# Causal attention of a decoder layer: units and P*V products placed after single score banks, with three maximum units ahead

## What was changed

The unit of the schedule becomes one score bank (36 steps a group) in place of two (18 steps). Units of the next group run three ahead instead of one. The two halves of a full unit stand after two successive score banks, the half in the upper rows of the array first. The two halves of a P*V quad stand after successive score banks; no step holds two. The turn of the maxima comes after bank 31, and all rows of Q are copied inside the group on ScalarE, after banks 31 and 32. VectorE takes one maximum of the next group before the row copies and two after them. The warm-up products ahead of a group's first unit are four in place of two, and they wait for the maximum that frees their bank. In the last but one group, twelve stand in place of two.

```diff
--- before.py
+++ after.py
@@ -1502,7 +1502,7 @@
         full = [("full", t, s) for t in range(TB, NK) for s in range(2)]
         high = [("q3", 1, 0), ("q3", 1, 1), ("q2", 1, 0), ("q2", 1, 1), ("q1", 1, None)]
         UNITS = low + full + high
-        NU, AHEAD = len(UNITS), 1
+        NU, AHEAD = len(UNITS), 3
         FIRST_FULL, FIRST_HIGH = len(low), len(low) + len(full)
 
         QUADS = [("k0", 0), ("k1", 0), ("k2", 0), (0, 1), (1, 1), (2, 1), (3, 1), ("k0", 1), ("k1", 1), ("k2", 1)]
@@ -1525,13 +1525,10 @@
 
 
 
-        NS = NB_ // 2
-        UNITS_AT = {0: (1,), 2: (2, 3), 3: (4,), 4: (5,), 5: (6,), 6: (7,), 7: (8, 9), 8: (10,), 9: (11,), 10: (12,), 11: (13,), 12: (14, 15), 13: (16,),
-                    14: (17,), 17: (18,)}
-
-        TURN_AT, ROWS_AT = 16, (33, 1)
-        PV_AT = [(3, 4), (5, 6), (6,), (8, 8), (9, 10), (11, 12), (13, 14), (16, 17), (18, 19), (19,)]
-        O_AT = (15, 5)
+        UNIT_AT = {3: 3, 4: 4, **{FIRST_FULL + n: 6 + 2 * n for n in range(8)}, 13: 22, 14: 23, 15: 25, 16: 26, 17: 28, 18: 30, 19: 33, 20: 35}
+        TURN_AT, ROWS_AT = 31, (31, 32)
+        PV_AT = [(8, 9), (12, 13), (14,), (17, 18), (19, 20), (23, 24), (27, 28), (34, 35), (38, 39), (40,)]
+        O_AT = (14, 5)
 
         SE = self.steps("a_e", [f"e{b}" for b in range(NB_)])
         SC = self.steps("a_c", [f"c{u}" for u in range(NU)])
@@ -1662,10 +1659,13 @@
                 e.sem_inc(self.SR.sem, 1)
                 tile = lambda t: slice(t * P, (t + 1) * P)
                 rows_of = lambda r2: slice(HALF * r2, HALF * r2 + HALF)
-                def unit_start(m, u):
+                def unit_start(m, u, spare=None):
 
                     n = n_half * (m // 2 + 1)
                     if u == 0:
+                        if spare is not None:
+                            e.wait_ge(VC.sem, VC.at(f"c{NU - 2}", m - 1))
+                            warm(4, spare)
                         e.wait_ge(s_k[0][m % 2], n)
                         e.wait_ge(s_q[0][m % 2], n)
                         if m >= 2:
@@ -1692,7 +1692,7 @@
                     kind, t, s = UNITS[u]
                     q = m % 2
                     last = e.matmul(PS[:, ring(g, slot) + r2, :], Q[q][rows_of(r2), s, tile(t)], K[q][rows_of(r2), s, 0:BLK], start=True, stop=True)
-                    if r2 == 1:
+                    if r2 == 0:
                         last.then_inc(SC.sem, 1)
                 def unit_diagonal(m, u, g, slot):
 
@@ -1709,22 +1709,22 @@
                         return e.matmul(cols, self.ident2[R, part, :], self.maskq2[R, part, :].unsqueeze(1).broadcast_to((HALF, n, P)), start=False, stop=part == 1)
                     quarters = [x.rearrange("p (c n) -> p c n", n=P) for x in bank]
                     if kind == "q3":
-                        for r2 in (0, 1):
+                        for r2 in (1, 0):
                             scores(r2, 0, s, TB * h + 3, 4 * P)
                         cols = [x[:, 3:4, :] for x in quarters]
                     elif kind == "q2":
-                        for r2 in (0, 1):
+                        for r2 in (1, 0):
                             scores(r2, 0, s, TB * h + 2, 3 * P)
-                        for r2 in (0, 1):
+                        for r2 in (1, 0):
                             scores(r2, 3 * P, s, TB * h, P)
                         cols = [x[:, 2:4, :] for x in quarters]
                     else:
                         for s in range(2):
-                            for r2 in (0, 1):
+                            for r2 in (1, 0):
                                 scores(r2, 2 * P * s, s, TB * h + 1, 2 * P)
                         cols = [x[:, 1:4:2, :] for x in quarters]
                     for part in range(2):
-                        for r2 in (0, 1):
+                        for r2 in (1, 0):
                             last = mask(r2, part, cols[r2])
                     last.then_inc(SC.sem, 1)
                 def turn(m, g, slot):
@@ -1821,36 +1821,35 @@
                 e.wait_ge(self.FV.sem, self.FV.at("klo", NB - 1))
                 e.wait_ge(self.FA.sem, self.FA.at("v", NB - 1))
                 warm(4, 7)
-                turn(0, -1, NU - AHEAD + 1)
                 for u in range(AHEAD):
                     unit_start(1, u)
                     unit_diagonal(1, u, -1, NU - AHEAD + u + (u > 0))
+                    if u == 0:
+                        turn(0, -1, NU - AHEAD + 1)
                 for g in range(NG - 1):
-                    for c in range(NS):
-                        scores(g, 2 * c)
-                        scores(g, 2 * c + 1)
-                        for n in UNITS_AT.get(c, ()):
+                    for b in range(NB_):
+                        scores(g, b)
+                        for n, at in UNIT_AT.items():
                             m, u, slot = g + 1 + n // NU, n % NU, n - AHEAD + (n > NU)
-                            if m < NG:
-                                unit_start(m, u)
-                                if u == 0:
-                                    warm(2, ring(g, slot))
+                            if m < NG and b == at:
+                                unit_start(m, u, ring(g, slot))
                                 if UNITS[u][0] == "full":
-                                    for r2 in (0, 1):
-                                        unit_full(m, u, r2, g, slot)
+                                    unit_full(m, u, 1, g, slot)
                                 else:
                                     unit_diagonal(m, u, g, slot)
-                            else:
+                            elif m < NG and b == at + 1 and UNITS[u][0] == "full":
+                                unit_full(m, u, 0, g, slot)
+                        if b == TURN_AT and g + 1 < NG:
+                            turn(g + 1, g, NU - AHEAD + 1)
+                        if g + 2 == NG and b in (UNIT_AT[18], UNIT_AT[19], UNIT_AT[20]):
+                            if b == UNIT_AT[18]:
                                 e.wait_ge(VC.sem, VC.at(f"c{NU - 2}", g + 1))
-                                warm(2, ring(g, NU - AHEAD))
-                        if c == TURN_AT:
-                            turn(g + 1, g, NU - AHEAD + 1)
+                            warm(4, ring(g, NU - AHEAD))
                         for k in range(NQD):
-                            for half, at in enumerate(PV_AT[k]):
-                                if at == c:
-                                    pv(g, k, half)
-                                elif g and at == c + NS:
-                                    pv(g - 1, k, half)
+                            if b in PV_AT[k]:
+                                pv(g, k, PV_AT[k].index(b))
+                            if g and b + NB_ in PV_AT[k]:
+                                pv(g - 1, k, PV_AT[k].index(b + NB_))
                 def quad_scores(k):
                     for b in banks_of(k):
                         scores(NG - 1, b)
@@ -1860,7 +1859,7 @@
 
                 quad_scores(0)
                 for k in range(NQD):
-                    if PV_AT[k][0] >= NS:
+                    if PV_AT[k][0] >= NB_:
                         quad_sums(NG - 2, k)
                 quad_scores(1)
                 e.wait_ge(s_r, n_r)
@@ -1919,6 +1918,7 @@
                     self.f_hi(e, m, 1, TF)
                     self.f_values_copy(e, m, AF)
                 row_half(0, 0)
+                row_half(0, 1)
                 e.wait_ge(self.s_st, 16 * 4 * NB)
                 for g in range(NG - 1):
                     for b, (k, j) in enumerate(BANKS):
@@ -1930,10 +1930,8 @@
                             sums_out(g, 0)
                         if g and b == O_AT[1]:
                             sums_out(g - 1, 1)
-                        if b == ROWS_AT[1]:
-                            row_half(g, 1)
-                        if b == ROWS_AT[0]:
-                            row_half(g + 1, 0)
+                        if b in ROWS_AT:
+                            row_half(g + 1, ROWS_AT.index(b))
                         if g + 2 == NG and b in (25, 28):
                             self.weights_hi(e, 0, (b - 25) // 3)
                 def last_exps(k):
@@ -1948,7 +1946,6 @@
                         e.wait_ge(SE.sem, SE.at(f"e{b}", NG - 1))
                         e.activation(last_buf[k][:, j, :], PS[:, bank_of(NG - 1, b), :], ACT.Exp).then_inc(A.sem, 1)
                 last_exps(0)
-                row_half(NG - 1, 1)
                 sums_out(NG - 2, 1)
                 last_exps(1)
                 last_exps(2)
@@ -1997,10 +1994,10 @@
                     e.tensor_copy(part_cols(0), nm[:, :, :, :]).then_inc(VP.sem, 1)
                     e.wait_ge(VP.sem, VP.at("hi", m))
                     e.tensor_tensor(part_cols(1), nm[:, :, :, :], part_cols(0).bitcast(F32), ALU.subtract).then_inc(VP.sem, 1)
-                def row_half(m, h):
-                    if h == 0:
```

(15 more changed lines are left out.)

## The program it belongs to

```python
def reference(x, ...):
    ...
    def _block_fwd(x, ...):
        ...
        q = (h @ Wq + bq).reshape(B, S, H, hd).transpose(0, 2, 1, 3)
        k = (h @ Wk + bk).reshape(B, S, H, hd).transpose(0, 2, 1, 3)
        v = (h @ Wv + bv).reshape(B, S, H, hd).transpose(0, 2, 1, 3)
        scores = jnp.einsum('bhqd,bhkd->bhqk', q, k) / hd ** 0.5
        causal = jnp.tril(jnp.ones((S, S), dtype=bool))
        scores = jnp.where(causal, scores, -jnp.inf)
        attn = jax.nn.softmax(scores, axis=-1)
        o = jnp.einsum('bhqk,bhkd->bhqd', attn, v).transpose(0, 2, 1, 3).reshape(B, S, D)
        a = o @ Wo + bo + x
        ...   # layer norm, router, top 2 of 8 experts
        return moe + a
    x = _layernorm(x + _L0_attn_ref(x, ...), axis=-1)    # gated linear attention
    x = _layernorm(x + _L0_xattn_ref(x, ...), axis=-1)   # attention to 64 gathered rows
    x = _layernorm(x + _L0_ffn_ref(x, ...), axis=-1)     # _block_fwd
    return x
```

## The kernel as it stood

| what | value |
|---|---|
| median of 3 runs | 1438.83 us (1437.82 to 1439.43) |
| profiled execution | 1439.43 us, span 1437.5 us |
| TensorE busy in the span | 1319.7 us (92%) |
| VectorE busy | 985.1 us (69%) |
| ScalarE busy | 635.9 us (44%) |
| GpSimd busy | 138.8 us (10%) |
| mean granted TensorE clock of the core | 0.961 |

### One profiled run, no edit

One profiled execution on the slowest core, in us unless ns is written; L12 is line 12 of the kernel. 1 busy time (PEld: TensorE's weight loads), 2 busy tenths in 40 slices (PEclk: granted clock), 3 DMA queues, 4 the chain that ended last, 5 costly groups with the idle time before them and its releaser, 6 DMA issues.

```text
span 1437.5 us, 18712 instructions
## 1 busy us (share of the span) xinstructions
PE 1319.7 (92%) x7455; PEld 976.4 (68%) x7455; DVE 985.1 (69%) x1424; ACT 635.9 (44%) x920; POOL 138.8 (10%) x217
## 2 busy tenths in 40 slices
PE   8786658998889999998999999999999999999997
PEld 6463426666665545555888878888888888888886
DVE  7999967677777888884766665564655646556566
ACT  5577563333336777786433243332323323222232
POOL 5000020000222332321000000000000000000000
PEclk9998878999898999998999999999999999999999
DMA  4000001000451221120300012110111101010001
GB/s 133 1 1 0 0 0 34 0 1 1 161 178 31 60 56 52 50 77 5 103 16 1 16 30 67 30 59 8 45 36 44 45 8 59 30 37 15 1 15 44
DMA packets 38582, 55.75 MB, mean 39 GB/s; under 512 B 8960, under 2 KB 23728, under 8 KB 38496
## 3 DMA queue, kind: packets, MB, share of 16 engines
q1 hardware_dynamic: 33312, 43.67, 10.1%
q0 software_dynamic: 3648, 10.09, 2.5%
q10 hardware_dynamic: 1536, 0.81, 0.2%
HBM read 43.73 MB, written 10.55 MB: 38 GB/s over the span
## 4 chain that ended last, share of the span: by engine, by line
PE 50%; DVE 2%; issue 0%; ACT 0%; DVEq 0%
PE PS L2355 24%; PE PS L2368 23%; PE PS L120 1%; PE PS L112 0%; PE PS L2374 0%; PE PS L2131 0%; PE PS L2153 0%; DVE OT_all L2487 0%; DVE r_st L2207 0%; DVE r_on L2224 0%; DVE r_on L2204 0%; PE PS L2387 0%; DVE X L2216 0%; DVE x_st L2504 0%; DVE x_mid L2478 0%
## 5 line engine op out<-in xcount | busy, mean ns | idle before, releaser
L2355 PE MATMUL PS<-x_h,x_w 128*128 128x512 f32 x1536 | 400.5, 396 | 0.3 <-ACT x_bias L2429 0.3
L2427 ACT ACTIVATE x_g<-PS,x_bias 128x512 f32<-128x512 f32 x256 | 176.0, 687 | 487.7 <-PE PS L2355 487.6
L2368 PE MATMUL PS<-x_mid,x_w 128*128 128x512 f32 x1488 | 383.8, 393 | 0.0
L2355 PEld LDWEIGHTS PS<-x_h,x_w 128*128 128x128 f32 x1536 | 286.9, 188 | 65.6 <-ACT x_bias L2429 0.5
L2368 PEld LDWEIGHTS PS<-x_mid,x_w 128*128 128x128 f32 x1488 | 279.7, 188 | 64.1
L2478 DVE CAST x_mid<-x_g 128x512 fp32r<-128x512 f32 x256 | 109.3, 427 | 270.6 <-ACT x_g L2427 270.5
L1991 DVE TENSOR_REDUCE a_M<-PS 128x2 f32<-128x1024 f32 (+1 forms) x144 | 170.7, 1222 | 38.1 <-PE PS L1709 29.4
L2480 DVE TENSOR_TENSOR x_mid<-x_g,x_mid 128x512 fp32r<-128x512 f32 x256 | 177.3, 693 | 8.8
L1928 ACT ACTIVATE f_parts<-PS 128x512 f32<-128x512 f32 x224 | 121.1, 599 | 39.7 <-PE PS L1763 33.2
L1786 PE MATMUL PS<-f_parts,aV 128*32 128x256 f32 (+1 forms) x960 | 76.5, 401 | 0.0
L506 DVE TENSOR_TENSOR_SCAN qh<-decay,qh 128x1024 f32<-128x1024 f32 x32 | 73.0, 2281 | 0.0
(11 more groups left out here) (359 smaller groups left out, 1669.1 us busy)
## 6 DMA issues: line engine op xcount, KB each, us to landing
x_raw<-L_ffn_e_w SPq DMA_DIRECT2D x32, 512.0 KB, 3.8
qk_parts<-f_parts SPq DMA_DIRECT2D x16, 512.0 KB, 3.5
x_wb<-route_w POOLq DMA_DIRECT2D x31, 256.0 KB, 3.5
aK<-qk_parts SPq DMA_DIRECT2D x96, 64.0 KB, 2.7
aQ<-qk_parts SPq DMA_DIRECT2D x96, 64.0 KB, 2.6
X<-x SPq DMA_DIRECT2D x4, 512.0 KB, 7.6
out<-X SPq DMA_DIRECT2D x4, 512.0 KB, 3.0
O<-itok_BxSx SPq DMA_DIRECT2D x2, 256.0 KB, 8.1
```

The source lines that it names most:

```text
L2355: last = e.matmul(PS[:, f % 2, :], w1[n % 2][u][:, kt, f * P:(f + 1) * P], self.rows(v, k)[:, kt, :], start=m == 0 and kt == 0, stop=m == ...
L2368: last = e.matmul(PS[:, 2 + 2 * (it % 2) + d, :], w2[n % 2][v][:, f, d * P:(d + 1) * P], mid[u][:, f % RM, :], start=f == 0 and m == 0, st ...
L2427: e.activation(g[s % RG][:, :], PS[:, f % 2, :], ACT.Gelu, bias=b1[:, n, f:f + 1]).then_inc(A.sem, 1)
```

## On the chip

Run time went up by 1.3%.

| kernel | median us | lowest to highest | ratio to before, 95% interval |
|---|---|---|---|
| before | 1438.53 | 1437.82 to 1439.43 | |
| changed | 1457.03 | 1455.49 to 1460.31 | 1.0128, 1.0109 to 1.0146 |

The change makes the kernel 18.5 us slower. The profiled execution of the changed kernel took 1460.47 us, its span is 1458.5 us: 21.0 us over the span before.

A forecast was written before the change was run, and what follows sets the result against it. No engine is full; TensorE sets the pace, losing time at switches between scores and P*V. Net 1.05 + 0.4 + 0.2 - 0.6 = 1.05 us, times seven groups 7 us: 1446 us, 8 times in 10 between 1435 and 1459.

The forecast's parts named there:

- switches of the array: Attention groups, TensorE: three more changes between row-tiled scores and column-tiled P*V, 0.35 us each, cost 1.05 us a group.
- lone scores: At b = 2, 24, 27 and 34 a single score without a partner between switches: about 0.1 us each, 0.4 us.
- The give-back of 0.6 us: Single-bank steps, three units ahead and rows copied before the group ends remove waits: 0.6 us a group back.
- Warm-up products: Two extra ones a group cost at most 0.5 us, part of it in a wait anyway: 0.2 us charged.
- The strongest way to the other side: On TensorE no gaps, pairs overlap across switches, all 1.65 us a group recovered: 1428 us; chance of faster 0.20.

## Review

### Why the time went up by 18.5 us and not by 7

**The direction, and the path.** The prediction said slower, for 1446 us (1435 to 1459); 1457.03 was measured. It was right that no engine is full on average in the attention and that the order of TensorE's program sets the pace there, and that the expert stage is untouched (from the last turn to the end 1.2 us more). The size was off by a factor of 2.5: a steady group became 2.6 us longer (31.8 against 29.2), and the prediction had 1.05.

**The main cause, and the step that failed.** The 2.6 us a group have two parts of about the same size. Moving nothing but the P*V halves of the changed kernel back to their old places brought it from 1.0128 of the kernel before to 1.0069 (1447.59 us): 0.6%, 8.5 us. The other part came with the new hand-over between groups: with whole units and P*V halves in the old places and only the hand-over and the units' places new, the kernel took 1446.76 us, 1.0068, 9.4 us over the kernel before and 1.4 us a group (30.6 against 29.2). The prediction had 1.05 + 0.4 us a group for more switches of the array and lone scores, and moving the P*V halves took off 1.3, so that sum was near in size. For the new hand-over it gave back 0.6 us a group for waits that go and charged 0.2 for warm-up products. The give-back of 0.6 us is the step that failed: the hand-over, which was to gain 0.4 us a group, cost 1.4. These 1.8 us a group are 12.6 us over seven groups, as much as the miss of 11.5.

**Switches of the array: a fair price, but not the rule of the time.** The prediction counted three more switches a group between the products with half the array's rows and the P*V products with a quarter of its columns, at 0.35 us each, 7 us in all. The changed trace agrees with the price: a step of one score, one half unit and one P*V half takes 1.00 us, which leaves 0.33 us for the switch after 0.24 for the pair and 0.43 for the half. The Trainium skill, page TensorEngine Tiling (Array Packing), section Key Properties, says that a change of the tiling mode drains TensorE; the rows agree in that a slot costs time beyond its products. But the changed kernel with its P*V halves packed into 15 slots, three of them moved one step later, took 1461.25 us, no faster than the 1457 of the changed one. With the same 15 slots at the old, evenly spread places it took 1447.59. As shares of the kernel before these are 1.0168 and 1.0069: the places alone are worth 1% at an equal number of slots. A forecast from the number of slots cannot tell these two apart, so the near match of 1.45 and 1.3 us is in part luck.

**How the places of the P*V halves cost time.** A maximum takes VectorE 1.22 us, and 18 of them, one for each unit, stand in every group. The Trainium skill, page VectorE: DVE Perf Modes, section on the TRN2 errata, has 120 cycles plus one per element at 0.96 GHz for a source in PSUM, an estimate of 1.19 us for 1024 elements, and the trace agrees within 3%. The old step of two scores, a unit and one P*V half took 1.24 us, the length of a maximum, so that VectorE ran through the body almost without a gap (1.02 us of waits for 11 maxima). The new tables put four P*V halves after four successive banks, 17 to 20, and others after 8 and 9 and after 12, 13 and 14; a unit stands only at every second bank, so between banks 17 and 20 a unit takes 2.0 us, and VectorE waits 0.5 to 0.8 us for each of four units. Where units then come close together, TensorE waits for VectorE: 0.67 us behind bank 23, and 0.4 us each behind banks 12 and 18, which the profile counts as busy time. These three waits, 1.4 us, and the two slots more between banks 6 and 30, 0.66 us, stand against the 1.8 us by which that stretch was longer than with the old places. The kernel with the old places has a wait of its own, 0.7 us between banks 14 and 17, so the sum closes only roughly. How the 8.5 us divide between fewer slots and even spacing is not shown: no run has 18 slots spread evenly. The prediction had no term for VectorE's pace. It read VectorE's 24.47 busy microseconds of 30 as not full; as an average over the group that hid that in the body VectorE had almost no room.

**The hand-over between groups.** Less is known of what in it costs 9.4 us. By the traces, two more warm-up products take 0.46 us a group (four stand for 1.12 us, two for 0.66), and TensorE is idle 1.4 us in the new hand-over against 0.8 in the old. In it the third unit waits for ScalarE's second row copy, whose banks it needs, 0.55 us of idle TensorE a group; and in both kernels with the old P*V places the P*V products wait 0.6 us a group for GpSimd's masking, which the changed kernel does not, so their hand-over is 0.5 us longer than the changed kernel's. But the waits move: with only two units ahead the time was 1444.81 us, and with ScalarE's copies also at their old places 1446.03, neither clearly different from 1446.76. The next group's first unit stands five banks earlier than before and close to the landing of its K load: with only two warm-up products ahead of it TensorE stood 0.83 us for that load in the group looked at. With that unit behind the turn the kernel was 26.0 us over the kernel before in place of 9.4, as the turn after bank 31 is too early for VectorE's maxima (1.1 us of waiting at each turn) and the clock fell in some groups. The turn two banks earlier, the first unit ahead of it and the warm-up products that fill the wait depend on each other. Which of them carries the 9 us stays open.

**Warm-up products: half right.** The prediction had 0.2 us a group for the two additional ones, and at full clock the run with two took 0.2 us less a group. It missed what they hold: with two in place of four the granted clock fell to 0.50, the 1.2 GHz level, after some hand-overs, the groups there took 33.9 to 37.1 us, and the kernel 1464.11 us, up to 1470.

**The strongest way to the other side.** The case for 1428 us was that steps of one bank let the exponentials and the maxima run without gaps and TensorE's 1.65 us of idle time go. Idle time of TensorE hardly changed (28.37 against 28.35 us busy of 30); what became longer is the time in which TensorE shows as busy.

### What to carry to other kernels

When two engines hand work to each other through two buffers, look at the pace of each stretch, not at the busy share: a step whose length equals the other engine's instruction (here 1.24 us against 1.22) is full, though that engine shows as busy for 80% of the stretch. Spread the work that only one of them does, here the P*V halves, evenly over the steps of the other: the same 18 halves in bunches and in three more slots cost 8.5 us, and putting them into fewer slots without spreading them gained nothing. Before work is taken further ahead, write down what it then stands in front of: its load, the buffer it needs, and the wait that the old order covered.

### What the runs showed of the hardware

A pair of half-array products of different kinds, one score in one half of the rows and one half unit in the other, overlaps as well as two of one kind. Both start at 517.12 us in the changed kernel, and four such products of 512 columns took 0.66 us up to the P*V products, whether as two pairs of one kind (509.37 to 510.04 before) or as mixed pairs (512.59 to 513.25 with split units and the old P*V places).

The clock of TensorE hung on little in this hand-over. With two products of 128 x 512 less, and a wait of 0.83 us for a load behind them, the granted clock fell from 1.00 to 0.50; the changed kernel with four of these products kept 1.00 from 460 to 640 us. That is one trace of each. Of the four executions with two products one took 1455.76 us, no more than the changed kernel, so the fall does not come in every execution.
